# A vision tower on one core: the ends of two feed-forward stages in another order, and the last output by tiles

## The chip, the cores and the metric

The kernel runs on one core of a Trainium2 chip, in one launch. The metric is the device time of that core in microseconds. One core has five engines with a queue each, which meet only at semaphores: TensorE (products and transposes, into the eight banks of PSUM), VectorE, ScalarE, GpSimd, and SyncE, whose queue here issues the transfers.

## What is computed

A batch of 16 images becomes 1024 tokens of 192 features (16 x 64). The reference, cut to its order:

```python
x = layernorm(patches @ patch_w + patch_b) * g + b + position table
identity = x
x = gelu(x @ ff1_w + ff1_b) @ ff2_w + ff2_b          # first feed-forward
x = windowed_attention(x) @ proj_w + proj_b + identity
x = gelu(x @ ff1_w + ff1_b) @ ff2_w + ff2_b + x      # second feed-forward
h = x + quantized_attention(layernorm(x))            # 12 heads, fake_quant at each step
h = h + new_gelu(layernorm(h) @ W0 + b0) @ W1 + b1   # third feed-forward, mixed weights
```

`fake_quant` rounds a whole tensor to 127 steps of its largest magnitude, so each such step needs a maximum over everything before it.

## The kernel before

**Tiles.** The tokens lie in 8 tiles of 128 (TILES), worked on as 4 duos of two tiles (DUOS) and 2 halves of 512 tokens (HALVES). The hidden width of 768 is 6 blocks of 128 (FM).

**A feed-forward.** To keep precision with 16-bit products, each operand is split in a high and a low part. Per half: VectorE normalises a duo (`norm`), ScalarE writes its high part (`second_input`, `third_input`), VectorE the low part (`low_input`); TensorE turns the half (`stack`, two banks) and copies bring it into `xt`; then for each of the 6 blocks TensorE makes 5 products (`hidden`), ScalarE the gelu (L554), VectorE the high part of even blocks (L921) and ScalarE of odd ones (L544), VectorE the low part (L911, `split_hidden`, which counts `h_ready` up). `out_tokens` then makes a duo's output: per tile 18 products, three for each block, in one bank (L1508). VectorE adds the residual. In the second feed-forward this is `second_sum(u)`: the addition (L1179) and the statistics for the next norm (L835, L838), from which GpSimd makes the reciprocal deviation (`layer_norm_rstd`, L440 and L441). In the third it is `output(u)` (L1426), and SyncE writes the duo out (L404).

**What sets the order.** `task_list` gives one order of all uses of PSUM banks; task n has bank n mod 8, and TensorE begins a task only when the engine named by `drained` has emptied the bank eight tasks earlier. TensorE's own order is written by hand and has to agree with it. Each other engine runs its list as written. `hold_clock(n)` issues n products of no use into a bank that is free; they have line L1465.

**Around the change.** At the end of the second feed-forward TensorE's order is hidden 0 to 2 of the second half, output duo 0, hidden 3 and 4, duo 1, hidden 5, duo 2, duo 3, the first stack of the attention (`normalised_stack(0)`, lines L1479 and L1485), five clock-holding products, raw queries and keys of the first half (L1813), its raw values, the second stack. VectorE splits the six blocks of the second half with `second_sum(0)` among them, and does norm, sums and low parts of the other duos after them; then two maxima of raw features and the copy (L1234) of the second stack's other bank. The third feed-forward has the same order of blocks. In it `stacked("cT", 1)` on ScalarE copies both banks of the second stack (L530, L535) between the fourth gelu and the fifth, and GpSimd adds the output bias to the residual (L506) as soon as the last low input is there.

Of the kernel before, what the change touches and what calls it, by code (L numbers as in the profile page):

```python
# [21 lines left out]
ALU = mybir.AluOpType  # L22
# [39 lines left out]
def task_list():  # L62
# [45 lines left out]
    t += second[:3] + [("ff2b", 0)] + second[3:5] + [("ff2b", 1)] + second[5:] + [("ff2b", 2), ("ff2b", 3)]  # L108

    def raw(kind, h):  # L110
        return [(kind, h, c) for c in range(CHUNKS)]

    t += raw("aT", 0) + raw("aq", 0) + raw("ak", 0) + [("av", 0), ("av", 1)]
# [10 lines left out]
    t += second[:3] + [("ff2c", 0)] + second[3:5] + [("ff2c", 1)] + second[5:] + [("ff2c", 2), ("ff2c", 3)]  # L124
# [14 lines left out]

F16_1536 = 0x6600  # L140
# [9 lines left out]
def build_tower(nc, x, patch_w, consts, mix, rows, cols, ff1_w, ff2_w, qkv_w, proj_w,  # L150
                w_in, w_out, w_fc, w_proj, out):
    with ExitStack() as ctx:
# [169 lines left out]
        def drained(name):  # L322

            k, a, b = (name + (0, 0))[:3]
            if k == "red":
# [12 lines left out]
                "sq": ("s_exp", a + 1), "xqT": ("xiT_ready", a + 1), "back": ("x4_ready", a + 1), "cT": ("xtb_ready", 2) if (a, b) == (0, 1) else ("xt_ready", 8 + two - a),  # L338
# [3 lines left out]
        def full(eng, *name):  # L342

            eng.wait_ge(task_done, TASK[name] + 1)
            return banks[TASK[name] % BANKS]
# [9 lines left out]
        def half(h):  # L355
            return slice(h * HALF, (h + 1) * HALF)
# [15 lines left out]
        def _(sp):  # L372
# [29 lines left out]
            for u in range(DUOS):  # L402
                sp.wait_ge(s["out_ready"], u + 1)
                sp.dma_start(out[:, 2 * u:2 * u + 2, :], xr[:, 2 * u:2 * u + 2, :]).then_inc(s["dma_out"], 16)  # L404
            sp.wait_ge(s["dma_out"], 16 * DUOS)

        @block.gpsimd
        def _(pool):
# [94 lines left out]
            pool.wait_ge(s["xs3_ready"], 8)  # L503
            for u in range(DUOS):
                a = slice(2 * u, 2 * u + 2)
                pool.tensor_tensor(x1p[:, a, :], x3[:, a, :], over(b1_row[:], 2), ALU.add).then_inc(s["x4b_ready"], 1)  # L506

        @block.scalar
        def _(act):
# [283 lines left out]
            for u in (0, 1):  # L793
                third_input(u)
            bank = full(act, "cT", 0, 0)
            act.activation(xt[:, 1:3, half(0)], bank[:, :].bitcast(F16).rearrange("p (z t) -> p z t", z=2),
                           ACT.Copy).then_inc(s["xt_ready"], 1)
            for u in (2, 3):
                third_input(u)
            for h in range(HALVES):  # L800
                gelu("ff1c", h, b0_col, pm[:, 6:7], pm[:, 5:6],
                     between=lambda m: stacked("cT", 1) if (h, m) == (0, 3) else None)

        @block.vector
        def _(dve):
# [386 lines left out]
            split_hidden(pw[:, 27:28], lambda m: second_sum(0) if m == 3 else None)  # L1192

# [23 lines left out]
            norm(0, DUOS, "xn_ready")  # L1217
            second_sum(1)
            low_input(0, 0)
            normal_maxima(58, 0, 1)  # L1220
            norm(1, DUOS, "xn_ready")
            second_add(2)
            low_input(1, 0)
            second_stats(2)
            second_sum(3)
            norm(2, DUOS, "xn_ready")
            normal_maxima(59, 1, 1)
            norm(3, DUOS, "xn_ready")
            low_input(2, 0)
# [176 lines left out]

            for h in range(HALVES):
                if h == 0:
                    for u in (0, 1):
                        third_sum(u)  # L1410
                        third_stats(u)
                else:
                    third_sum(2)
                    third_sum(3)
                    bank = full(dve, "cT", 0, 1)
                    dve.tensor_copy(xt[:, 0, half(0)], bank[:, 0:HALF // 2].bitcast(F16)).then_inc(s["xtb_ready"], 1)
                    third_stats(2)
                    third_stats(3)
                for u in (2 * h, 2 * h + 1):
                    norm(u, 2 * DUOS, "xn3_ready")  # L1420
                for u in (2 * h, 2 * h + 1):
                    low_input(u, DUOS)
            def output(u):
                bank = full(dve, "ff2c", u)
                dve.wait_ge(s["x4b_ready"], u + 1)
                dve.scalar_tensor_tensor(out=duo(xr, u), in0=bank[:, 0:2 * D].rearrange("p (t n) -> p t n", t=2),  # L1426
                                         scalar=pm[:, 9:10], in1=duo(x1p, u), op0=ALU.mult,
                                         op1=ALU.add).then_inc(s["out_ready"], 1)

            split_hidden(pm[:, 5:6])  # L1430
            split_hidden(pm[:, 5:6], lambda m: output(0) if m == 3 else None)
            for u in range(1, DUOS):
                output(u)

        @block.tensor
        def _(pe):
# [87 lines left out]
            pairs = [(m, a, b) for m in range(FM) for a, b in ((0, 0), (1, 0), (0, 1))]  # L1524

            def out_tokens(stage, u, w, base):

                def hidden_ready(i, n):
                    if i == 0 and n % 3 == 0:
                        pe.wait_ge(s["h_ready"], base + FM * (u // 2) + pairs[n][0] + 1)  # L1530

                to_tokens((stage, u), u, lambda t, n: hh[:, pairs[n][1], pairs[n][0], 128 * t:128 * t + 128],
                          lambda n: w[:, pairs[n][2], pairs[n][0], :], len(pairs), hidden_ready)
# [263 lines left out]
            out_tokens("ff2b", 3, ff2_hl, 2 * FM)  # L1797

# [22 lines left out]

            pe.wait_ge(s["wq_ready"], 1)
            normalised_stack(0)
            hold_clock(5)
# [121 lines left out]
            pe.wait_ge(s["xt_ready"], 11)  # L1946
# [6 lines left out]
            out_tokens("ff2c", 3, pj_hl, 4 * FM)  # L1953
# [76 lines left out]
```

## Time and profile before

| | us |
|---|---|
| median of 3 runs (lowest, highest) | 253.26 (252.13, 254.16) |
| the profiled execution: device time | 250.33 |
| its span, first to last instruction | 248.5 |
| TensorE busy in it | 208.4 |
| VectorE busy | 199.6 |
| ScalarE busy | 138.4 |
| GpSimd busy | 53.9 |

The durations of all rows are of the one profiled execution, whose own time is the second line; its span leaves out 1.8 us around it. Busy times are of the whole span and say nothing of which engine sets a given stage.

### The profile page before, as it was taken

The page shows a single profiled execution, that of the slowest core. Times are in us where ns is not written, and L with a number is a line of the kernel's source. Part 1 is how long each engine was busy: PE and PEld are TensorE (multiplying, and loading weights), DVE is VectorE, ACT ScalarE, POOL GpSimd, SP SyncE. Part 2 cuts the span into 40 slices and gives each one's busy share as a digit, 9 for nine tenths or more (in the row PEclk, how much of TensorE's full clock was granted, in tenths as well). Part 3 has the DMA queues.
Part 4 walks back from the last instruction along what each step waited for, and adds up shares of the span by engine and source line. Part 5 has one row for each costly group of instructions (what it writes and reads, how often), then busy time and mean ns, then how long its engine had stood idle before and what let it go on. Part 6 is the DMA issues. An engine that isn't in the chain of part 4 may idle for free.

```text
span 248.5 us, 4898 instructions
## 1 busy us (share of the span) xinstructions
PE 208.4 (84%) x1945; PEld 134.2 (54%) x1945; DVE 199.6 (80%) x448; ACT 138.4 (56%) x213; POOL 53.9 (22%) x86
## 2 busy tenths in 40 slices
PE   8799989899998999798997986939668407998985
PEld 3798344436654998563777553612334203344864
DVE  1398999989898795759938999999998796889631
ACT  4005678343248677158552677979865393369420
POOL 7011300060110033030011503626450201264000
PEclk9999999999999999999999999986999955899999
DMA  7999401100000000000000000000000000000102
GB/s 233 405 371 211 132 0 29 69 0 4 0 3 1 3 3 0 3 0 3 0 0 3 1 0 3 4 0 1 3 0 3 0 0 1 0 3 0 34 16 79
DMA packets 4570, 10.05 MB, mean 40 GB/s; under 512 B 617, under 2 KB 2217, under 8 KB 4548
## 3 DMA queue, kind: packets, MB, share of 16 engines
q1 hardware_dynamic: 4116, 9.28, 11.4%
q10 hardware_dynamic: 432, 0.47, 0.5%
q8 instruction: 15, 0.25, 0.4%
q14 instruction: 7, 0.06, 0.1%
HBM read 8.96 MB, written 0.79 MB: 39 GB/s over the span
## 4 chain that ended last, share of the span: by engine, by line
DVE 40%; PE 39%; ACT 9%; issue 5%; POOL 3%; DMA 2%; SPq 0%; DVEq 0%; ACTq 0%; POOLq 0%
PE bank L1508 8%; PE bank L1519 8%; DVE hh L911 4%; PE bank L1544 3%; DVE hh L1341 3%; DVE amc L1274 3%; PE bank L1465 2%; DMA x_sb<-in_x 2%; DVE amc L1349 2%; PE bank L1716 2%; DVE stats L835 2%; POOL pt L485 2%; PE bank L1606 2%; PE bank L1628 1%; PE bank L1498 1%
## 5 line engine op out<-in xcount | busy, mean ns | idle before, releaser
L1519 PE MATMUL bank<-xt,ff_hl 128*128 128x512 f16 x120 | 27.5, 379 | 0.8 <-issue 0.5
L554 ACT ACTIVATE pt<-bank,cols_sb,pw 128x512 f32<-128x512 f32 x24 | 18.0, 772 | 9.8 <-PE bank L1519 9.7
L1465 PE MATMUL bank<-ff_hl,eye 128*128 128x512 f16 x73 | 19.7, 408 | 0.0
L911 DVE SCALAR_TENSOR_TENSOR hh<-pt,pw,hh 128x512 f16<-128x512 f32 x24 | 17.0, 746 | 3.2 <-ACT hh L544 2.8
L1519 PEld LDWEIGHTS bank<-xt,ff_hl 128*128 128x128 f16 x120 | 11.4, 98 | 14.3 <-ACT xt L530 1.0
L1498 PE MATMUL bank<-const_sb,amc 128*128 128x128 f32 x19 | 4.9, 309 | 15.5 <-DVE amc L1387 9.0
L1570 PE MATMUL bank<-wp_sb,x_sb 128*128 128x192 f32 x96 | 16.3, 328 | 1.5 <-DMA x_sb<-in_x 1.5
L1570 PEld LDWEIGHTS bank<-wp_sb,x_sb 128*128 128x128 f32 x96 | 15.7, 192 | 2.3 <-DMA wp_sb<-in_patch_w 1.8
L440 POOL TENSOR_SCALAR var_eps<-mv 128x2 f32<-128x2 f32 x12 | 3.0, 253 | 54.9 <-DVE mv L838 54.9
L1519 PE MATMUL bank<-xt,fc_hl 128*128 128x512 f16 x60 | 13.8, 380 | 1.1 <-ACT xt L535 0.9
L1508 PE MATMUL bank<-pj_hl,hh 128*128 128x192 f16 x144 | 12.5, 246 | 1.2 <-DVE hh L911 1.2
L1508 PE MATMUL bank<-ff_hl,hh 128*128 128x192 f16 x144 | 12.5, 246 | 1.2 <-DVE hh L911 1.2
L1508 PEld LDWEIGHTS bank<-ff_hl,hh 128*128 128x128 f16 x144 | 11.9, 98 | 2.2 <-DVE hh L911 1.5
L1508 PEld LDWEIGHTS bank<-pj_hl,hh 128*128 128x128 f16 x144 | 11.9, 98 | 2.2 <-DVE hh L911 1.5
L1498 PEld LDWEIGHTS bank<-const_sb,amc 128*128 128x128 f32 x19 | 2.2, 137 | 19.8 <-DVE amc L1387 9.2
L600 ACT ACTIVATE x_sb<-x_sb 128x512 f32<-128x512 f32 x12 | 7.0, 633 | 10.5 <-DVE x_sb L1039 10.5
L911 DVE SCALAR_TENSOR_TENSOR hh<-pt,pm,hh 128x512 f16<-128x512 f32 x12 | 9.9, 857 | 3.0 <-ACT hh L544 2.8
L554 ACT ACTIVATE pt<-bank,b_col,pm 128x512 f32<-128x512 f32 x12 | 8.9, 775 | 5.3 <-PE bank L1519 5.3
L566 ACT ACTIVATE vd<-xr 128x384 f16<-128x384 f32 x8 | 4.2, 523 | 12.8 <-DVE xr L844 12.8
L456 POOL TENSOR_TENSOR x_sb<-x_sb,rmax 128x512 f32<-128x512 f32 x4 | 4.2, 1044 | 32.8 <-DVE rmax L1047 32.8
L1465 PEld LDWEIGHTS bank<-ff_hl,eye 128*128 128x128 f16 x73 | 7.1, 106 | 7.4 <-issue 2.2
L1544 PE MATMUL bank<-km_all,qt 32*64 32x128 f32 x192 | 9.0, 274 | 1.1 <-ACT km_all L583 1.1
(281 smaller groups left out, 527.4 us busy)
## 6 DMA issues: line engine op xcount, KB each, us to landing
x_sb<-in_x SPq DMA_DIRECT2D x7, 384.0 KB, 8.8
wide_in<-in_ff_w SPq DMA_DIRECT2D x1, 768.0 KB, 8.3
wide_in<-in_w_fc SPq DMA_DIRECT2D x1, 768.0 KB, 4.2
out<-xr SPq DMA_DIRECT2D x4, 192.0 KB, 2.0
wp_sb<-in_patch_w SPq DMA_DIRECT2D x2, 288.0 KB, 4.1
wide_out<-in_ff_w SPq DMA_DIRECT2D x1, 576.0 KB, 11.1
win_sb<-in_w_in SPq DMA_DIRECT2D x1, 576.0 KB, 15.1
wide_out<-in_w_proj SPq DMA_DIRECT2D x1, 576.0 KB, 3.8
```

The lines of the kernel that those rows point to most:

```text
L485: pool.tensor_tensor(folded[:, i], v[:, :, 0:WIN // 2], v[:, :, WIN // 2:], ALU.add).then_inc(s["s_folded"], 1)
L554: act.activation(g32[:, n % PAIRS, :], bank[:, :], ACT.Gelu_apprx_tanh, bias=bias[:, m:m + 1], scale=scale).then_inc(s["g_ready"], 1)
L600: act.activation(v, v, ACT.Exp).then_inc(s["exp_ready"], 1)
L911: dve.scalar_tensor_tensor(out=hh[:, 1, m, half(h)], in0=g32[:, n % PAIRS, :], scalar=up, in1=hh[:, 0, m, half(h)], op0=ALU.mult, op1=ALU. ...
L1274: n = mark(dve.tensor_reduce(amc[:, 36 + k:37 + k], S[:, i:j, :], AX.XY, ALU.max, apply_absolute_value=True))
L1341: dve.tensor_tensor(s16[:, i, :].rearrange("p (a k) -> p a k", k=WIN), S[:, i, :].rearrange("p (a k) -> p a k", k=WIN), bc(rinv[:, i, :], ...
L1465: pe.matmul(banks[(at[0] + ahead) % BANKS][:, :], eye16[:], w2, start=True, stop=True)
L1498: ins = pe.transpose(bank[:, 128 * (j - a):128 * (j - a) + 128], amc[:, j:j + 1].to_broadcast([128, 128]), eye)
L1508: ins = pe.matmul(bank[:, D * i:D * i + D], lhs(2 * u + i, c), w(c), start=c == 0, stop=c == chunks - 1)
L1519: ins = pe.matmul(bank[:, :], w[:, z, c, 128 * m:128 * m + 128], xt[:, k, half(h)], start=n == 0, stop=n == len(products) - 1)
L1544: ins = pe.matmul(area, q[p, c, t0:t0 + WIN], k[p, c, :, t0:t0 + WIN], start=True, stop=offset is None)
L1570: ins = pe.matmul(bank[:, D * (t % 2):D * (t % 2) + D], x_sb[:, t, 128 * k:128 * k + 128], wp_sb[:, k, :], start=k == 0, stop=k == KP - 1)
```

## The change

1. `out_tokens`: the products of blocks 0 to 4 of both tiles of a duo come first, then the wait for block 5, then its products of both tiles.
2. Second feed-forward, VectorE: `second_sum(1)`, the norm of duo 0 and its maxima go between the splits of the second half (after the low part of block 4); the rest is put in another order, each duo's sum ahead of the maxima of the one before.
3. Second feed-forward, TensorE: duo 3 is no longer one piece. Tile 6's products, then the first stack's transposes, then tile 7's; the five clock-holding products between are dropped. `task_list` follows.
4. Third feed-forward: the second stack's larger bank is still copied by ScalarE, now after the third gelu; the other by VectorE, after the first low part.
5. GpSimd's four additions of the output bias wait for the third hidden block of the second half.
6. The third feed-forward's last duo becomes two outputs of one tile, each with bank, addition and transfer of its own (`OUTPUTS`); SyncE issues five transfers instead of four.

```diff
-    t += second[:3] + [("ff2b", 0)] + second[3:5] + [("ff2b", 1)] + second[5:] + [("ff2b", 2), ("ff2b", 3)]
+    t += second[:3] + [("ff2b", 0)] + second[3:5] + [("ff2b", 1)] + second[5:]
...
-    t += raw("aT", 0) + raw("aq", 0) + raw("ak", 0) + [("av", 0), ("av", 1)]
+    t += [("ff2b", 2)] + raw("aT", 0) + [("ff2b", 3)] + raw("aq", 0) + raw("ak", 0) + [("av", 0), ("av", 1)]
...
+OUTPUTS = [slice(2 * u, 2 * u + 2) for u in range(DUOS - 1)] + [slice(t, t + 1) for t in (TILES - 2, TILES - 1)]
...
-            for u in range(DUOS):
-                sp.wait_ge(s["out_ready"], u + 1)
-                sp.dma_start(out[:, 2 * u:2 * u + 2, :], xr[:, 2 * u:2 * u + 2, :]).then_inc(s["dma_out"], 16)
-            sp.wait_ge(s["dma_out"], 16 * DUOS)
+            for n, tiles in enumerate(OUTPUTS):
+                sp.wait_ge(s["out_ready"], n + 1)
+                sp.dma_start(out[:, tiles, :], xr[:, tiles, :]).then_inc(s["dma_out"], 16)
+            sp.wait_ge(s["dma_out"], 16 * len(OUTPUTS))
...
             pool.wait_ge(s["xs3_ready"], 8)
+            pool.wait_ge(task_done, TASK[("ff1c", 1, 2)] + 1)
...
-            bank = full(act, "cT", 0, 0)
-            act.activation(xt[:, 1:3, half(0)], bank[:, :].bitcast(F16).rearrange("p (z t) -> p z t", z=2),
-                           ACT.Copy).then_inc(s["xt_ready"], 1)
+
+            def third_stack(h):
+                bank = full(act, "cT", h, 0)
+                act.activation(xt[:, 1:3, half(h)], bank[:, :].bitcast(F16).rearrange("p (z t) -> p z t", z=2),
+                               ACT.Copy).then_inc(s["xt_ready"], 1)
+
+            third_stack(0)
...
-                     between=lambda m: stacked("cT", 1) if (h, m) == (0, 3) else None)
+                     between=lambda m: third_stack(1) if (h, m) == (0, 2) else None)
...
-            split_hidden(pw[:, 27:28], lambda m: second_sum(0) if m == 3 else None)
...
-            norm(0, DUOS, "xn_ready")
-            second_sum(1)
+            def first_half_out(m):
+                if m == 3:
+                    second_sum(0)
+                if m == 5:
+                    second_sum(1)
+                    norm(0, DUOS, "xn_ready")
+                    normal_maxima(58, 0, 1)
+
+            split_hidden(pw[:, 27:28], first_half_out)
+            norm(1, DUOS, "xn_ready")
             low_input(0, 0)
-            normal_maxima(58, 0, 1)
-            norm(1, DUOS, "xn_ready")
-            second_add(2)
             low_input(1, 0)
-            second_stats(2)
+            second_sum(2)
+            normal_maxima(59, 1, 1)
+            norm(2, DUOS, "xn_ready")
             second_sum(3)
-            norm(2, DUOS, "xn_ready")
-            normal_maxima(59, 1, 1)
+            low_input(2, 0)
             norm(3, DUOS, "xn_ready")
-            low_input(2, 0)
             low_input(3, 0)
...
+            def third_stack(h):
+                bank = full(dve, "cT", h, 1)
+                dve.tensor_copy(xt[:, 0, half(h)], bank[:, 0:HALF // 2].bitcast(F16)).then_inc(s["xtb_ready"], 1)
...
-            split_hidden(pm[:, 5:6])
+            split_hidden(pm[:, 5:6], lambda m: third_stack(1) if m == 1 else None)
             split_hidden(pm[:, 5:6], lambda m: output(0) if m == 3 else None)
-            for u in range(1, DUOS):
-                output(u)
+            for n in range(1, len(OUTPUTS)):
+                output(n)
...
+            def tile_products(area, t, w, ms, start, stop):
+
+                for m in ms:
+                    for n, (a, b) in enumerate(pairs):
+                        ins = pe.matmul(area, hh[:, a, m, 128 * t:128 * t + 128], w[:, b, m, :],
+                                        start=start and m == ms[0] and n == 0, stop=stop and m == ms[-1] and n == 2)
+                return ins
...
+                bank = begin(stage, u)
+                for i in range(2):
+                    for m in range(FM - 1):
+                        if i == 0:
+                            pe.wait_ge(s["h_ready"], base + FM * (u // 2) + m + 1)
+                        tile_products(bank[:, D * i:D * i + D], 2 * u + i, w, (m,), (i, m) == (0, 0), False)
+                pe.wait_ge(s["h_ready"], base + FM * (u // 2) + FM)
+                for i in range(2):
+                    ins = tile_products(bank[:, D * i:D * i + D], 2 * u + i, w, (FM - 1,), False, i == 1)
+                end(ins)
...
+            bank = begin("ff2b", 3, ahead=2)
+            tile_products(bank[:, 0:D], TILES - 2, ff2_hl, range(FM), True, False)
+            normalised_stack(0)
+            assert TASKS[at[0]] == ("ff2b", 3)
+            end(tile_products(bank[:, D:2 * D], TILES - 1, ff2_hl, range(FM), False, True))
             pe.wait_ge(s["wq_ready"], 1)
-            normalised_stack(0)
-            hold_clock(5)
...
-            pe.wait_ge(s["xt_ready"], 11)
+            pe.wait_ge(s["xt_ready"], 10)
+            pe.wait_ge(s["xtb_ready"], 3)
...
-            out_tokens("ff2c", 3, pj_hl, 4 * FM)
+            for n in (DUOS - 1, DUOS):
+                end(tile_products(begin("ff2c", n)[:, 0:D], OUTPUTS[n].start, pj_hl, range(FM), True, True))
```

## Rows read from the trace of the kernel before

**Rows 1.** The page, part 4: the chain that ended last, share by engine.
```profile
DVE 40%; PE 39%; ACT 9%; issue 5%; POOL 3%; DMA 2%; SPq 0%; DVEq 0%; ACTq 0%; POOLq 0%
```

**Rows 2.** Timeline, TensorE, 125 to 147: start, us, what, [idle before <- releaser].
```profile
127.89 1.24 PE L1519 MATMUL bank<-xt,ff_hl 128*128 128x512 f16 x5
...
131.60 4.88 PE L1508 MATMUL bank<-ff_hl,hh 128*128 128x192 f16 x57 [1.23 <-DVE hh L911]
136.86 0.61 PE L1479 MATMUL bank<-eye,vd 128*128 128x128 f16 x8 [0.38 <-issue]
...
139.12 2.76 PE L1813 MATMUL bank<-xt,win_q 128*96 128x512 f16 x12
...
143.07 0.62 PE L1479 MATMUL bank<-eye,vd 128*128 128x128 f16 x8 [0.20 <-DVE vd L876]
...
145.70 1.47 PE L1813 MATMUL bank<-xt,win_q 128*96 128x512 f16 x6 [0.91 <-ACT xt L689]
```

**Rows 3.** Timeline, VectorE, 126 to 147.
```profile
130.79 0.75 DVE L911 SCALAR_TENSOR_TENSOR hh<-pt,pw,hh 128x512 f16<-128x512 f32 x1 [2.78 <-ACT hh L544]
131.46 0.66 DVE L844 TENSOR_SCALAR xr<-x,mv,rstd 128x192 f32<-128x192 f32 x2
132.04 0.61 DVE L1179 SCALAR_TENSOR_TENSOR x<-bank,pw,x1p 128x384 f32<-128x384 f32 x1
...
133.34 0.25 DVE L838 BATCH_NORM_AGGREGATE mv<-stats 128x2 f32<-128x6 f32 x2
...
133.95 0.55 DVE L1203 TENSOR_REDUCE amc<-xr 128x1 f32<-128x384 f32 x1
...
141.78 1.23 DVE L876 TENSOR_TENSOR vd<-xr,vd 128x384 f16<-128x384 f32 x2
...
145.19 0.41 DVE L1234 COPY xt<-bank 128x512 f16<-128x512 f16 x1
```

**Rows 4.** Timeline, TensorE, 215 to 249.
```profile
225.52 3.41 PE L1519 MATMUL bank<-xt,fc_hl 128*128 128x512 f16 x15 [0.86 <-ACT xt L535]
...
237.94 1.40 PE L1508 MATMUL bank<-pj_hl,hh 128*128 128x192 f16 x15
240.58 4.88 PE L1508 MATMUL bank<-pj_hl,hh 128*128 128x192 f16 x57 [1.24 <-DVE hh L911]
```

**Rows 5.** Timeline, VectorE, 219 to 249: the last addition.
```profile
245.50 0.62 DVE L1426 SCALAR_TENSOR_TENSOR xr<-bank,pm,x1p 128x384 f32<-128x384 f32 x1 [2.35 <-PE bank L1508]
```

**Rows 6.** The page, part 6: queue, count, size, us to landing.
```profile
out<-xr SPq DMA_DIRECT2D x4, 192.0 KB, 2.0
```

**Rows 7.** Timeline, ScalarE, 126 to 147 and 219 to 245.
```profile
141.90 0.52 ACT L566 ACTIVATE vd<-xr 128x384 f16<-128x384 f32 x1 [0.69 <-DVE xr L844]
...
220.69 2.10 ACT L554 ACTIVATE pt<-bank,b_col,pm 128x512 f32<-128x512 f32 x3
...
227.44 0.72 ACT L544 ACTIVATE hh<-pt,pm 128x512 f16<-128x512 f32 x1
```

**Rows 8.** Timeline, GpSimd, 126 to 147.
```profile
134.19 0.71 POOL L441 TENSOR_TENSOR rstd<-var_eps,neghalf 128x2 f32<-128x2 f32 x1
```

**Rows 9.** Timeline, GpSimd, 219 to 247.
```profile
221.52 4.68 POOL L506 TENSOR_TENSOR x1p<-x,b_row 128x384 f32<-128x384 f32 x4 [2.00 <-DVE vd L876]
```

**Rows 10.** Line L921, 215 to 240: least, median, most ns.
```profile
L921 DVE TENSOR_SCALAR hh<-pt,pm x6: 475/482/1324, 221.5 to 235.0; 128x512 f16<-128x512 f32 x6
```

**Rows 11.** Groups by form, VectorE, 0 to 60: busy us, mean ns.
```profile
L853 DVE SCALAR_TENSOR_TENSOR x<-xr,mv,rows_sb 128x192 f32<-128x192 f32 x8 | 3.0, 410 | 0.1
```

**Rows 12.** Line L404, the output transfers.
```profile
DMA to landing us min/median/max: 2.0/2.0/2.0
```

**Rows 13.** Stretches: busy PE, PEld, DVE, ACT, POOL; granted clock, DMA share, GB/s.
```profile
140.00:161.00 21.00, 17.42 (x283) 11.21 (x282) 19.71 (x33) 16.93 (x31) 7.25 (x8) 1.00 0.01 2
164.00:168.00 4.00, 2.44 (x9) 0.77 (x9) 3.55 (x8) 2.67 (x4) 1.73 (x1) 0.70 0.00 0
200.00:214.00 14.00, 7.17 (x33) 3.42 (x34) 11.16 (x34) 7.52 (x12) 2.92 (x6) 0.52 0.00 1
```

More of the change, by code:

```diff
@@ L123, in task_list @@
     t += stack("cT", 0) + first[:4] + stack("cT", 1) + first[4:]
-    t += second[:3] + [("ff2c", 0)] + second[3:5] + [("ff2c", 1)] + second[5:] + [("ff2c", 2), ("ff2c", 3)]
+    t += second[:3] + [("ff2c", 0)] + second[3:5] + [("ff2c", 1)] + second[5:] + [("ff2c", 2), ("ff2c", 3), ("ff2c", 4)]
     return t
@@ L337, in drained @@
                 "ap": ("pti_ready", PAIRS * a + b + 1), "ao": (f"ao{b}_ready", a + 1), "skip": (f"ao{a}_ready", 1), "y": ("yr_ready", CHUNKS * b + a + 1),
-                "sq": ("s_exp", a + 1), "xqT": ("xiT_ready", a + 1), "back": ("x4_ready", a + 1), "cT": ("xtb_ready", 2) if (a, b) == (0, 1) else ("xt_ready", 8 + two - a),
+                "sq": ("s_exp", a + 1), "xqT": ("xiT_ready", a + 1), "back": ("x4_ready", a + 1), "cT": ("xtb_ready", a + 2) if b else ("xt_ready", 9 + a),
                 "ff1c": ("g_ready", 24 + FM * a + b + 1), "ff2c": ("out_ready", a + 1),
@@ L1414, in _ @@
                     third_sum(3)
-                    bank = full(dve, "cT", 0, 1)
-                    dve.tensor_copy(xt[:, 0, half(0)], bank[:, 0:HALF // 2].bitcast(F16)).then_inc(s["xtb_ready"], 1)
+                    third_stack(0)
                     third_stats(2)
@@ L1422, in _, with output @@
                     low_input(u, DUOS)
[L1423 to L1427, printed above, removed]
+            def output(n):
+                bank = full(dve, "ff2c", n)
+                tiles = OUTPUTS[n]
+                count = tiles.stop - tiles.start
+                dve.wait_ge(s["x4b_ready"], min(n, DUOS - 1) + 1)
+                dve.scalar_tensor_tensor(out=xr[:, tiles, :], in0=bank[:, 0:count * D].rearrange("p (t n) -> p t n", n=D),
+                                         scalar=pm[:, 9:10], in1=x1p[:, tiles, :], op0=ALU.mult,
                                          op1=ALU.add).then_inc(s["out_ready"], 1)
-            split_hidden(pm[:, 5:6])
+            split_hidden(pm[:, 5:6], lambda m: third_stack(1) if m == 1 else None)
             split_hidden(pm[:, 5:6], lambda m: output(0) if m == 3 else None)
-            for u in range(1, DUOS):
-                output(u)
+            for n in range(1, len(OUTPUTS)):
+                output(n)
         @block.tensor
@@ L1521, in hidden @@
                     end(ins)
-            pairs = [(m, a, b) for m in range(FM) for a, b in ((0, 0), (1, 0), (0, 1))]
-            def out_tokens(stage, u, w, base):
[L1528 to L1533, printed above, removed]
+            pairs = [(0, 0), (1, 0), (0, 1)]
+            def tile_products(area, t, w, ms, start, stop):
[4 more added lines that the diff above has]
+                return ins
+            def out_tokens(stage, u, w, base):
+                bank = begin(stage, u)
[8 more added lines that the diff above has]
+                end(ins)
             def scores(stage, h, q, k, pairs=range(PAIRS), offset=None):
@@ L1796, in _ @@
             out_tokens("ff2b", 2, ff2_hl, 2 * FM)
-            out_tokens("ff2b", 3, ff2_hl, 2 * FM)
             terms = [(0, 0), (1, 1), (1, 2)]
```

## The prediction

> **What bounds the kernel now.** I read the chain of waits first, since shares of busy time average stages with different limits. It is made of VectorE work and TensorE work in almost equal parts [rows 1], so the question is which of the two ends last in the two places that the change touches: the end of the second feed-forward (128 to 146 us) and the third feed-forward (215 to 248.5 us). For each I then read TensorE's timeline with its idle time, then that of the engine it waits for.
>
> In the first place TensorE ends the last hidden block at 129.13, does 15 products of tile 4, and stands 1.23 us until the split of that block [rows 2]. VectorE stands 2.78 us before that split, then works with little rest up to the low parts of duos 2 and 3, which end at 143.01 [rows 3]. TensorE is through with its own queue at 142.87 and starts the second stack at 143.07, at VectorE's word [rows 2]. So VectorE's queue sets this place: work taken off it counts, and TensorE's 1.23 us alone would count for nothing.
>
> In the third feed-forward it is TensorE. It goes through but for two holes: 0.86 us before the second half's hidden blocks, released by ScalarE's copy of the turned input, and 1.24 us before the last 57 products, released by the split of the last block [rows 4]. After its end come one addition of 0.62 us [rows 5] and one transfer, 2.0 us to landing [rows 6].
>
> **The change part by part.**
> 1. *Norm inside the splits (VectorE).* second_sum(1), norm(0) and the maxima of duo 0 move ahead of the last split, into the 2.78 us hole. They cost 1.55 (132.04 to 133.59), 0.66 and 0.55 [rows 3], together 2.76. The hole opens at 128.01 and TensorE ends duo 1's products a few hundredths later, so they end at about 130.85 and the split starts at 130.9 instead of 130.79: 0.1 lost. From there I walk the new order with these durations. The split takes 0.75, to 131.65; norm(1) to 132.3; low(0) and low(1), 0.6 each by the pair at 141.78, to 133.5 (ScalarE's high part of duo 1, 0.52 [rows 7], runs beside low(0)); sum(2) to 135.05; the maxima to 135.6. Then norm(2) waits for GpSimd: in the trace from the end of the statistics at 133.59 to the end of rstd at 134.90 it was 1.31 us [rows 3, 8], so 136.35, a new hole of 0.75. norm(2) to 137.0, sum(3) to 138.55, low(2) to 139.15, rstd at 139.85 (a hole of 0.7), norm(3) to 140.5, ScalarE's 0.52 to 141.05, low(3) to 141.65. Against 143.01 that is **1.4 us** earlier. Bounds: 0.8 if the two holes grow by 0.3 us each, 2.2 if the hops come down towards the 0.71 us of rstd alone. I take 1.4, the value of this stage's own rows. Behind low(3) the order is unchanged: two feature maxima, then the copy at 145.19 that releases TensorE at 145.70 [rows 2, 3].
> 2. *Block order and transposes between the tiles (TensorE).* 57 products take 4.88 us [rows 4], 0.085 each. Tile 5's first 15 now stand ahead of the wait for block 5, about 1.25 us of work into the 1.23 us hole. Then six products to about 132.2 and tile 6 (18 products, 1.5 us) to 133.7. The stack needs VectorE's low(1) at 133.5, so it starts at 133.7 instead of 136.86; its 1.0 us of transposes are followed by tile 7 to 136.25, and ScalarE's two copies run beside tile 7. The first raw products start at about 136.3 instead of 139.12 [rows 2]; the five clock-holding products of that gap drop out. Of these 2.8 us nothing reaches the end by itself: the queue then waits for low(3) at 141.65, after an idle of about 1.4 us. I count it at nothing; but TensorE's own queue, which ended at 142.87, would have held the stack there, so it is what lets part 1 through.
> 3. *Third stack split between ScalarE and VectorE.* ScalarE drops the copy that released TensorE at 225.52, and does the other right after the third gelu, which ends at 222.79 [rows 7]: to about 223.8. VectorE's copy of 0.41 us [rows 3] runs behind its first low part. Both are done before TensorE ends its ten products at 224.66 (225.52 less the idle), so the hole goes: **0.86 us** (bounds 0 and 0.86). Behind ScalarE's copy are queued high(1) and gelus 3 to 5, the first up to 1 us later; behind VectorE's one hi and one low part. Their reader is output duo 0, which needs block 5 at about 224.66 + 3.41 + 30 x 0.083 = 230.5 [rows 4]; ScalarE is through with high(5) at 228.16 now [rows 7] and no later then, as one copy less makes up for the order.
> 4. *Block order in the third feed-forward.* 15 products of tile 5 go ahead of the wait into the hole: **1.24 us**, all of the hole [rows 4]. Lower bound 1.0, if the split comes 0.2 us late.
> 5. *GpSimd's additions later.* They are last in GpSimd's queue; nothing waits behind them. Now they run at 221.5 to 226.2 [rows 9], and a hi part that takes 0.48 us takes up to 1.32 there [rows 10]. They move to behind the third block of the second half, about 228.0 to 232.8, and the slowing moves along: four operations of VectorE at about 1.35 each. I walk it: low(0,5) from 228.15 to 229.5 (TensorE asks at 230.5), hi and low of block 0 to 232.2, hi of block 2 to 232.9, two low parts of 0.75 to 234.4, output(0) to 235.0, hi and two low parts to 237.0. TensorE asks for that last one, block 4, at about 238.3. So 1.3 us of cover: counted at nothing, and at up to 1.2 us if the cover is gone. The additions themselves are ready long before outputs 1 to 4. The Trainium skill (GPSIMD Engine Reference, Key points) says that GpSimd shares its SBUF interfaces with VectorE, with contention for instructions in a two-port mode or with two SBUF inputs; by it output(0), with one SBUF input, isn't slowed, and the sum stays.
> 6. *End by tiles.* The last two tiles have banks, additions and transfers of their own. The last addition is 128x192 instead of 128x384: 0.62 becomes about the 0.41 of the nearest operation of that width [rows 11], **0.2 us**. The last transfer is 96 KB instead of 192 KB. No row shows that size at an idle queue; bounds are 0 (all of the 2.0 us fixed) and 1.0 (all of it proportional). I take **0.2**, nearer to fixed, since all four transfers took 2.0 us, whatever ran beside them [rows 12]. SP issues five instead of four; the fourth lands about when the fifth is issued. The Trainium skill (DMA: Bandwidth & Descriptors, Latency and other measured facts) puts most of a fixed cost of about 2 us down to the round trip of the receipt; by that the sum would be 0.2 less.
>
> Sum: 1.4 + 0.86 + 1.24 + 0.2 + 0.2 = 3.9 us. The profiled execution took 250.33 (span 248.5); it becomes 246.4, span 244.6. It was a quick one: the median is 253.26, 2.9 above. I take the same 3.9 off it: **249.3 us**.
>
> **The rivals.**
> - *The middle gain stays away.* norm(2) and norm(3) now each wait for GpSimd with less queued between them; if the hops, the sums and ScalarE's part run a little longer, low(3) comes at 143 after all. For it: two new holes by my own walk. Against: the moved 2.76 us fit a hole that the trace shows. Gain 2.5: 250.8.
> - *The additions collide.* If their slowing delays VectorE by 1.3 us more than in my walk, block 4 holds TensorE, and up to 1.2 us come back: 250.5. For it: 1.32 against 0.48. Against: in the trace the same slowing lies on operations that TensorE didn't wait for, as ScalarE released both ends of that stretch.
> - *The clock falls in the middle (slower).* Five clock-holding products go and TensorE idles 1.4 us before the second stack. The granted clock was 1.00 from 140 to 161, 0.70 in 164 to 168, and 0.52 from 200 to 214, where TensorE was busy half of the time [rows 13]. If it fell at 141 to the 1.2 GHz level and stayed as long as in that second stretch, to 154 or so, the stack costs 1.0 more, the raw products of 2.8 us another 2.8, the reduction and the first scores some 1.2: 5.0, net 1.1 slower, 254.4. It decides from where the low stretch outlasts some 10 us. Against: between 128 and 141 TensorE would be busier than now. The Trainium skill (TensorE: Matmul & The Clock Gate, The HAM clock gate) has the throttled state as the default that only activity releases; that speaks against dropping such products, and the rows agree for holes much longer than this one.
> - *More than forecast.* The last transfer scales with its size and GpSimd's hops are short: 1.2 more, 248.1.
> - *It does nothing that shows*, because TensorE's or VectorE's order has a wait that I don't see: 253.
>
> **How the numbers follow.** Forecast 0.62, middle away 0.14, collision 0.08, clock 0.05, more 0.07, nothing 0.04. The three runs before spread over 2 us, more than any term here, so a median may lie 0.7 off by itself; under 1% (2.5 us) can't be told from no change. Range 247.4 to 251.2: from "more" to "middle away", with that spread. Faster by over 1% means under 250.7: the forecast, "more", most of the collision and some of the first rival, 0.80. Slower by over 1% needs a worse clock than I priced: 0.04.
>
> **What would show it.** Right: TensorE's idle before the products of block 5 gone in both places; the second stack at about 141.7 and VectorE's copy behind it at 143.8; the hidden blocks of the second half starting without a wait; slow hi and low parts at 228 to 233 and none at 221 to 226; 2.7 us instead of 3.1 from TensorE's end to the end of the span. Wrong: a granted clock under 1 before 155, the second stack at 143, or the products of the second half waiting for low parts queued behind output(0).

## The result, and the profile after

The changed kernel took 248.80 us (median of 6 runs, 247.65 to 249.89), the kernel before beside it 253.71 (252.13 to 254.79). The ratio is 0.987 with an interval of 0.982 to 0.991: 3.4 us faster (2.3 to 4.5), where 3.9 was forecast. The two medians alone lie 4.9 us apart, which is more than that interval allows, and no run here settles which is nearer; I go by the ratio. The profiled execution took 247.65, its span is 245.9 against 248.5. Some executions of either kernel are over 1.5% longer at a lower granted clock: all ratios leave them out, and as the traces of experiments 8 and 10 are of such executions, only distances within a stage are read from those two.

TensorE at the end of the second feed-forward, after the change (timeline, columns as in [rows 2]):

```profile
128.40 1.24 PE L1535 MATMUL bank<-xt,ff_hl 128*128 128x512 f16 x5
129.48 4.79 PE L1546 MATMUL bank<-ff_hl,hh 128*128 128x192 f16 x54
134.11 0.61 PE L1495 MATMUL bank<-eye,vd 128*128 128x128 f16 x8
...
135.00 1.66 PE L1546 MATMUL bank<-ff_hl,hh 128*128 128x192 f16 x18
136.52 2.76 PE L1839 MATMUL bank<-xt,win_q 128*96 128x512 f16 x12
...
142.77 0.95 PE L1495 MATMUL bank<-eye,vd 128*128 128x128 f16 x8 [2.50 <-DVE vd L882]
...
145.48 3.17 PE L1839 MATMUL bank<-xt,win_q 128*96 128x512 f16 x12
```

The hole of 1.23 us in [rows 2] is gone. But this execution was already 0.51 us late at the last hidden block (its end is 129.64, before 129.13), a difference that arose at the start, where TensorE waited for images until 8.17 instead of 7.68. So I measure every middle stage from that block's end, which I call H. The second stack began at H + 13.94 before and at H + 13.13 after: 0.8 us gained, not 1.4. The raw products behind it, which start 0.1 to 0.2 us after VectorE's copy, came at H + 16.57 before and H + 15.84 after. TensorE stands idle for 2.5 us ahead of the stack, not for 1.4.

VectorE and GpSimd in the same stage, after the change:

```profile
131.31 0.75 DVE L917 SCALAR_TENSOR_TENSOR hh<-pt,pw,hh 128x512 f16<-128x512 f32 x1
...
136.40 0.67 DVE L850 TENSOR_SCALAR xr<-x,mv,rstd 128x192 f32<-128x192 f32 x2 [0.70 <-POOL rstd L442]
...
139.88 1.68 DVE L850 TENSOR_SCALAR xr<-x,mv,rstd 128x192 f32<-128x192 f32 x2 [0.91 <-POOL rstd L442]
142.16 0.56 DVE L882 TENSOR_TENSOR vd<-xr,vd 128x384 f16<-128x384 f32 x1 [0.59 <-ACT vd L568]
```

```profile
139.79 1.38 POOL L467 MEMSET ff_hl<- 128x1536 f32 x1
```

The last split lies 1.67 after H, as before (130.79 - 129.13 = 1.66): moving 2.76 us into the hole cost nothing. Both new holes for GpSimd are there (0.70, 0.91; forecast 0.75, 0.7). What is off is one norm of two tiles, norm(3): 1.68 us instead of 0.67, and GpSimd clears a buffer just then. The rest of the walk ran early: norm(3) began at H + 10.24, where the walk had it at 139.85, H + 10.72.

The kernel before has the same pair, in the timelines of VectorE and GpSimd:

```profile
140.18 1.69 DVE L844 TENSOR_SCALAR xr<-x,mv,rstd 128x192 f32<-128x192 f32 x2 [0.15 <-POOL rstd L441]
```

```profile
140.09 1.38 POOL L466 MEMSET ff_hl<- 128x1536 f32 x1
```

The granted clock after the change (stretches; the figure ahead of the DMA share):

```profile
140.00:142.50 2.50, 0.28 (x4) 0.05 (x1) 1.91 (x3) 0.90 (x2) 1.17 (x1) 1.00 0.01 3
143.00:146.00 3.00, 3.00 (x21) 1.54 (x19) 3.00 (x5) 1.87 (x4) 0.00 (x0) 0.50 0.00 0
157.00:163.00 6.00, 6.00 (x114) 3.88 (x107) 6.00 (x6) 5.97 (x12) 2.79 (x2) 0.50 0.02 4
198.00:214.00 16.00, 7.34 (x32) 3.45 (x33) 12.59 (x37) 9.51 (x15) 3.41 (x8) 0.50 0.00 1
```

Before, it was 1.00 from 140 to 161 [rows 13]. Now TensorE falls to 1.2 GHz right behind the idle time, and once more at 157, while it is fully busy.

The third feed-forward, TensorE, then VectorE, then GpSimd, then two lines of the page's part 6:

```profile
222.49 5.57 PE L1535 MATMUL bank<-xt,fc_hl 128*128 128x512 f16 x25
227.90 3.13 PE L1546 MATMUL bank<-pj_hl,hh 128*128 128x192 f16 x36
...
235.99 1.24 PE L1535 MATMUL bank<-xt,fc_hl 128*128 128x512 f16 x5
237.07 6.28 PE L1546 MATMUL bank<-pj_hl,hh 128*128 128x192 f16 x72
```

```profile
222.83 0.42 DVE L1418 COPY xt<-bank 128x512 f16<-128x512 f16 x1
...
228.55 1.22 DVE L927 TENSOR_SCALAR hh<-pt,pm 128x512 f16<-128x512 f32 x1
...
243.39 0.42 DVE L1442 SCALAR_TENSOR_TENSOR xr<-bank,pm,x1p 128x192 f32<-128x192 f32 x1 [1.07 <-PE bank L1546]
```

```profile
228.23 4.94 POOL L508 TENSOR_TENSOR x1p<-x,b_row 128x384 f32<-128x384 f32 x4 [8.55 <-PE bank L1535]
```

```profile
out<-xr SPq DMA_DIRECT2D x3, 192.0 KB, 2.0
out<-xr SPq DMA_DIRECT2D x2, 96.0 KB, 1.6
```

Both holes of [rows 4] are closed; the last 72 products run in one piece of 6.28 us, where 15 and 57 took from 237.94 to 245.46, 7.52. The last addition takes 0.42 instead of 0.62 and the last transfer lands after 1.6 instead of 2.0.

Where the span's 2.6 us came from, by differences of the same events in the two traces, in us (less is a gain): up to H +0.51; H to the second stack -0.81; from there to the reduction of the raw values +0.50 and on to that of the scores +0.61, both with TensorE at half clock in part of the stretch; to the reduction before the third norm -0.99, where the kernel before had its own low stretch; to the third stage's first stack +0.33; from there to the end -2.75. The sum is -2.60.

### The profile page after: what moved, and what is told of

Read it like the earlier page. It is cut to its first block, busy times and chain, and to the rows that moved or that the text cites. A ratio compares the mean times of both kernels' runs of the same rounds, so it can differ in the third digit from the quotient of the medians.

```text
span 245.9 us, 4890 instructions
## 1 busy us (share of the span) xinstructions
PE 209.9 (85%) x1940; PEld 136.5 (56%) x1940; DVE 200.4 (81%) x450; ACT 138.0 (56%) x212; POOL 54.6 (22%) x86
## 4 chain that ended last, share of the span: by engine, by line
DVE 44%; PE 41%; ACT 5%; issue 4%; DMA 2%; POOL 1%; SPq 0%; DVEq 0%; POOLq 0%
PE bank L1535 9%; PE bank L1546 7%; DVE hh L917 3%; PE bank L1572 3%; DVE hh L1350 3%; PE bank L1481 3%; DVE amc L1283 3%; DVE rmax L1289 3%; DMA x_sb<-in_x 2%; DVE amc L1358 2%; DVE rsum L1321 2%; PE bank L1744 2%; DVE stats L841 2%; PE bank L1524 2%; PE bank L1634 2%
## 5 line engine op out<-in xcount | busy, mean ns | idle before, releaser
L1481 PE MATMUL bank<-ff_hl,eye 128*128 128x512 f16 x68 | 21.3, 461 | 0.0
L1598 PE MATMUL bank<-wp_sb,x_sb 128*128 128x192 f32 x96 | 16.9, 336 | 1.4 <-DMA x_sb<-in_x 1.4
L1598 PEld LDWEIGHTS bank<-wp_sb,x_sb 128*128 128x128 f32 x96 | 16.3, 198 | 2.2 <-DMA wp_sb<-in_patch_w 1.7
```

What stands on the lines that cost most here:

```text
L1481: pe.matmul(banks[(at[0] + ahead) % BANKS][:, :], eye16[:], w2, start=True, stop=True)
L1598: ins = pe.matmul(bank[:, D * (t % 2):D * (t % 2) + D], x_sb[:, t, 128 * k:128 * k + 128], wp_sb[:, k, :], start=k == 0, stop=k == KP - 1)
```

## The experiments

Ratios are to the kernel before, run beside them on the same chip; the changed kernel's is 0.987. All edits but one start from the changed kernel. Few of the parts can be told apart by these ratios, so most readings rest on distances in the traces, one execution each. H is always the end of the last hidden block of the same trace.

**1. Only the third feed-forward's part.** The second one goes back to the old order (`task_list`, VectorE's list, TensorE's order with `hold_clock(5)`).

```diff
-            split_hidden(pw[:, 27:28], first_half_out)
+            split_hidden(pw[:, 27:28], lambda m: second_sum(0) if m == 3 else None)
...
+            out_tokens_old("ff2b", 3, ff2_hl, 2 * FM)
...
+            normalised_stack(0)
+            hold_clock(5)
```

> The third feed-forward's part alone (GpSimd's additions later, third stack split, block order, end by tiles); the second feed-forward as before. If the parts add as the traces of before and after show them (1.0 + 1.24 + 0.5), it takes 2.7 us off, ratio 0.989, and all of the change's gain is here or nearly. If the middle holds its 0.8 us up to the end, the whole change stays 0.8 us (0.3%) ahead of this one. If the middle's gain is lost to the clock, this one is as fast as the whole change or faster.

Measured: 0.988 (0.985 to 0.992), 3.0 us. So by the ratios nearly all of the change's gain is here. The second stack is back at H + 13.95.

**2. Only the second feed-forward's part.**

```diff
-            pool.wait_ge(task_done, TASK[("ff1c", 1, 2)] + 1)
...
-                     between=lambda m: third_stack(1) if (h, m) == (0, 2) else None)
+                     between=lambda m: stacked("cT", 1) if (h, m) == (0, 3) else None)
...
-            for n in (DUOS - 1, DUOS):
-                end(tile_products(begin("ff2c", n)[:, 0:D], OUTPUTS[n].start, pj_hl, range(FM), True, True))
+            out_tokens_old("ff2c", 3, pj_hl, 4 * FM)
```

> The second feed-forward's part alone; the third as before. The forecast's 1.4 us would be a ratio of 0.9945, the 0.8 us that the trace shows at the second stack 0.997; if the granted clock takes it back, 1.000. In its profile the second stack starts 13.1 us after the last hidden block's end (13.9 before), after 2.5 us of idle of TensorE, and the clock falls to half around 143 in some phases.

Measured: 0.998 (0.994 to 1.002). The stack is at H + 13.12 again and the clock falls behind the 2.49 us of idle time again. A gain of 0.8 us would be 0.997, none 1.000; the interval holds both, and the forecast's 0.9945 just.

**3. The clearing moved late.** GpSimd's clearing of 128x1536, whose reader comes some 20 us later, waits for the last low part.

```diff
             pool.wait_ge(task_done, TASK[("ff1b", 1, FM - 1)] + 1)
+            pool.wait_ge(s["xs3_ready"], 4)
             pool.memset(ff1_hl[:].bitcast(F32), 0.0).then_inc(s["vdi_zero"], 1)
```

> The changed kernel, with GpSimd's clearing of 128x1536 moved behind the last low part. Theory: the norm of duo 3 takes 1.68 us for its two tiles instead of 0.66 because that clearing (1.38 us) runs beside it; this term was missed in the forecast. Then the norm takes 0.66, the second stack starts 12.1 us after the last hidden block's end instead of 13.1, and the time falls by 1.0 us (ratio to before 0.4% lower than the changed kernel's). Rival: the norm is slow of itself or waits for something else; then it stays at 1.68 and nothing moves.

VectorE and TensorE in its trace (H is 130.50):

```profile
140.73 0.67 DVE L851 TENSOR_SCALAR xr<-x,mv,rstd 128x192 f32<-128x192 f32 x2 [0.90 <-POOL rstd L442]
```

```profile
142.60 0.62 PE L1496 MATMUL bank<-eye,vd 128*128 128x128 f16 x8 [1.47 <-DVE vd L883]
...
145.23 2.76 PE L1840 MATMUL bank<-xt,win_q 128*96 128x512 f16 x12 [0.91 <-ACT xt L692]
```

The norm takes 0.67, the stack starts at H + 12.10, 1.03 earlier, and the second raw products at H + 14.73, 1.1 earlier. The clearing now runs from 142.67 to 144.05 beside VectorE's two feature maxima, which take 1.21 and 1.20 us, as without it. The ratio is 0.981 (0.976 to 0.987), the median 247.23. The theory holds in each number of the stage; the intervals of 0.981 and 0.987 overlap, so of the end time it is shown only that it doesn't contradict.

**4. Holding products in the idle time.**

```diff
             raw_v(0)
+            hold_clock(8)
             normalised_stack(1)
```

> The changed kernel with 8 clock-holding products in TensorE's idle time of 2.5 us ahead of the second stack. If the idle time lets the clock fall (it was 0.50 from 143 to 146 and from 156.6 to 163.4 after the change, 1.00 before it), the clock stays up in 140 to 164 and the time falls by 0.3 to 0.8 us. If the fall comes from elsewhere, the low stretches stay and the time is the same.

In its trace (H is 128.41) TensorE, around the second stack and at the reduction of the raw values:

```profile
138.88 1.89 PE L1481 MATMUL bank<-ff_hl,eye 128*128 128x512 f16 x8
141.53 0.62 PE L1495 MATMUL bank<-eye,vd 128*128 128x128 f16 x8 [0.76 <-DVE vd L882]
...
144.15 2.76 PE L1839 MATMUL bank<-xt,win_q 128*96 128x512 f16 x12 [0.91 <-ACT xt L691]
...
149.97 0.32 PE L1514 MATMUL bank<-const_sb,amc 128*128 128x128 f32 x1 [1.31 <-DVE amc L1252]
```

The stack is at H + 13.12 as in the changed kernel; the granted clock is 1.00 up to 164. The reduction is at H + 21.56, where the changed kernel had H + 22.07 (151.71): the low stretch cost 0.5 us there. Ratio 0.984 (0.981 to 0.988), median 247.40, which doesn't tell it from the changed kernel.

That the holding products kept the clock up is not shown, though. Experiment 7 below has the changed kernel's order in this stage and no such products. In its trace (H is 129.20), TensorE, and a stretch with the clock, columns as in [rows 13]:

```profile
142.33 0.62 PE L1494 MATMUL bank<-eye,vd 128*128 128x128 f16 x8 [2.49 <-DVE vd L881]
...
150.78 0.54 PE L1513 MATMUL bank<-const_sb,amc 128*128 128x128 f32 x3 [1.31 <-DVE amc L1251]
```

```profile
142.00:150.00 8.00, 6.23 (x47) 3.69 (x47) 7.62 (x12) 6.39 (x12) 0.00 (x0) 1.00 0.01 2
```

Behind 2.49 us of idle time the clock stayed at 1.00 and the reduction came at H + 21.58. Five traces have this idle time (the changed kernel, experiments 2, 7, 8 and 9); in four of them the clock fell between 142 and 147, in this one it didn't. In the other nine, with at most 1.5 us there, it didn't fall in that place. So the idle time makes the fall likely, and its price of 0.5 us holds by two traces; whether it falls differs from one execution to the next.

**5. VectorE's new order with TensorE's old one.** The edit of experiment 1 on TensorE's side and in `task_list` alone.

> The changed kernel with TensorE's old order in the second feed-forward (no block order, no transposes between tiles, the five clock-holding products back), VectorE's new order kept. The forecast said that TensorE's own queue, which ended at 142.87 before (13.7 us after the last hidden block), would then hold the second stack. Then the stack starts 13.7 us after that block's end instead of 13.1, with idle time of TensorE near 0, and the time is 0.6 us above the changed kernel's. If VectorE alone sets it, the stack comes at 13.1 in this one too.

TensorE, H = 130.27:

```profile
132.75 4.88 PE L1546 MATMUL bank<-ff_hl,hh 128*128 128x192 f16 x57 [1.23 <-DVE hh L917]
...
142.32 1.15 PE L1524 MATMUL bank<-win_q,xt 128*128 128x192 f16 x12
143.54 0.62 PE L1495 MATMUL bank<-eye,vd 128*128 128x128 f16 x8
...
146.17 2.76 PE L1850 MATMUL bank<-xt,win_q 128*96 128x512 f16 x12 [0.91 <-ACT xt L691]
```

The hole of 1.23 us is back and TensorE has no idle time ahead of the stack, but the stack is at H + 13.27 and the second raw products at H + 15.90, where the changed kernel has 13.13 and 15.84. Ratio 0.988 (0.983 to 0.992). So here the block order, the transposes between the tiles and the dropped products of the middle bring 0.1 us. That is with the clearing beside norm(3): TensorE's old queue ends at 143.47, H + 13.20, so with the clearing late it would hold back the stack, which comes at H + 12.10 in experiment 3. Those two edits together were not run. VectorE's earlier low parts had also taken away the 0.38 us that TensorE stood before the first stack [rows 2], which I had left in its queue.

**6. The clearing late in the kernel before**, the same one line there.

> The kernel before with GpSimd's clearing behind the last low part, alone. The norm of duo 3 takes 0.67 instead of 1.69 here too. If TensorE's own queue is the cover that the forecast named, the second stack comes only 0.2 us earlier (13.7 instead of 13.9 after the last hidden block) and the time doesn't move; if VectorE alone sets the stack, it comes 1.0 earlier.

TensorE, H = 129.64:

```profile
143.22 0.61 PE L1480 MATMUL bank<-eye,vd 128*128 128x128 f16 x8
...
145.41 2.76 PE L1814 MATMUL bank<-xt,win_q 128*96 128x512 f16 x12 [0.49 <-ACT xt L690]
```

The stack is at H + 13.58, held by TensorE as the forecast had it, 0.36 earlier than before. But the second raw products are at H + 15.77 instead of H + 16.57: VectorE goes on with its two maxima meanwhile, and its copy, not the stack, is what they wait for. One line thus buys in that stage as much as the whole reordering of the second feed-forward (15.84), and the two don't replace each other: both together, in experiment 3, have H + 14.73. Over the kernel it shows nothing: 1.000 (0.997 to 1.003). In this trace too the clock was at half for most of 157 to 164, which can account for it; that isn't shown.

**7 to 9. The parts of the third feed-forward, one undone at a time.** First GpSimd's additions early again:

```diff
-            pool.wait_ge(task_done, TASK[("ff1c", 1, 2)] + 1)
```

> The changed kernel without the wait that puts GpSimd's additions later; they run at 221 to 226 again. Forecast's view: the slowing of VectorE's hi and low parts (0.48 to about 1.3 us) has cover in either place, so the time is the changed kernel's within 0.2 us and TensorE has no idle time from 222 to its end in either. Rival: with the stack copy now on VectorE behind the first low part, additions that run there delay that copy by some 1.6 us, to about 224.6, the end of TensorE's ten products, so TensorE waits up to 0.2 to 0.8 us before the second half's hidden blocks.

VectorE and TensorE:

```profile
221.56 1.31 DVE L926 TENSOR_SCALAR hh<-pt,pm 128x512 f16<-128x512 f32 x1
222.91 1.37 DVE L916 SCALAR_TENSOR_TENSOR hh<-pt,pm,hh 128x512 f16<-128x512 f32 x1
224.20 0.41 DVE L1417 COPY xt<-bank 128x512 f16<-128x512 f16 x1
```

```profile
222.40 5.70 PE L1534 MATMUL bank<-xt,fc_hl 128*128 128x512 f16 x25
...
229.26 2.15 PE L1545 MATMUL bank<-pj_hl,hh 128*128 128x192 f16 x24 [0.16 <-DVE hh L916]
...
236.38 1.24 PE L1534 MATMUL bank<-xt,fc_hl 128*128 128x512 f16 x5
```

The copy ends at 224.61 instead of 223.25 and TensorE's 25 products take 5.70 instead of 5.57; then output duo 0 waits for a low part. From 222.40 to the last hidden block it is 13.98 us, in the changed kernel 13.50. So the later additions are worth 0.5 us once the copy is on VectorE. The rival that I wrote beside the forecast's view has the copy's end right (224.6), but only 0.13 of the 0.48 us lies where it said, before the second half's hidden blocks; the rest is lost in output duo 0, which waits for low parts queued behind the copy. Ratio 0.984 (0.978 to 0.989), which by itself tells nothing.

Then the end by duo:

```diff
-OUTPUTS = [slice(2 * u, 2 * u + 2) for u in range(DUOS - 1)] + [slice(t, t + 1) for t in (TILES - 2, TILES - 1)]
+OUTPUTS = [slice(2 * u, 2 * u + 2) for u in range(DUOS)]
...
-            for n in (DUOS - 1, DUOS):
-                end(tile_products(begin("ff2c", n)[:, 0:D], OUTPUTS[n].start, pj_hl, range(FM), True, True))
+            out_tokens("ff2c", 3, pj_hl, 4 * FM)
```

> The changed kernel with the last output as one duo again: one bank, one addition of 128x384, one transfer of 192 KB. Forecast's view: 0.4 us more between TensorE's end and the end of the span (0.2 addition, 0.2 transfer), 3.0 instead of 2.6; if the transfer's time is fixed, 0.2 us; if it were proportional, 1.2.

TensorE ends at 247.51 and the span at 250.6: 3.1 us between them, in the changed kernel 2.55 (243.35 to 245.9). The end by tiles is worth 0.54, of it 0.2 the addition (0.62 to 0.42) and 0.4 the transfer (2.0 to 1.6). Ratio 0.983 (0.978 to 0.988).

Then both copies on ScalarE after the fourth gelu, the middle line of experiment 2's edit, with VectorE's copy dropped and TensorE's wait changed to match:

> The changed kernel with both copies of the third stage's second stack on ScalarE after the fourth gelu, as before. Forecast's view: the hole of 0.86 us before the second half's hidden blocks comes back, somewhat longer (about 1.0, as the change took 1.0 us off that stretch), and the time is 0.9 us above the changed kernel's. Rival: without GpSimd's additions beside it VectorE and with it ScalarE are ahead there, so the hole is smaller, 0.5 or less.

```profile
221.84 2.33 PE L1535 MATMUL bank<-xt,fc_hl 128*128 128x512 f16 x10
225.03 3.41 PE L1535 MATMUL bank<-xt,fc_hl 128*128 128x512 f16 x15 [0.86 <-ACT xt L537]
...
236.38 1.24 PE L1535 MATMUL bank<-xt,fc_hl 128*128 128x512 f16 x5
```

The hole of 0.86 us is back to the hundredth, and the stretch takes 14.54 us instead of 13.50, 1.04 more: the hole, and about 0.17 by which two runs of products (2.33 and 3.41) are longer than one of 25 (5.57). VectorE being ahead without the additions makes no difference to it. Ratio 0.984 (0.978 to 0.990). By their ratios these three kernels, each with a part undone, would be faster than the changed one (0.987). The traces say the opposite: parts of this size are below what ratios of different comparisons can rank.

**10 to 12. Towards a better version.** The clearing late with 5 holding products ahead of the second stack:

> The changed kernel with the clearing late and 5 clock-holding products ahead of the second stack. If the two gains are separate (the norm's 1.0 us and a clock that stays up in 140 to 164), about 1.5 us under the changed kernel, ratio to before 0.980; if the holding products only work against the longer idle that the clearing made, no better than the late clearing alone (0.9814).

0.979 (0.975 to 0.984), median 247.02. The stack is at H + 12.10 and the clock 1.00 from 128 to 166. The interval overlaps experiment 3's, so a gain by the holding products isn't shown. Then more holding products around the next reduction:

```diff
             spread("xn")
-            hold_clock(3)
+            hold_clock(8)
             spread("qkv")
-            hold_clock(8)
+            hold_clock(12)
```

> The same with 8 instead of 3 and 12 instead of 8 clock-holding products around the reduction after the raw products, where TensorE stands 1.3 and 1.1 us. If low activity there is what let the clock fall at 156 to 158 during the scores, the clock is 1.00 from 140 to 160 and the time is 0.3 to 0.6 us under the run without them; if not, no change, or longer by holding products that run into a low stretch.

0.981 (0.977 to 0.985), median 246.52. The clock is up to 165. So it was in experiments 4, 7 and 10 without them, so these add nothing that is shown; the low stretch lies at 165 to 169 instead. Last, with `hold_clock(12)` instead of 15 ahead of the third feed-forward:

> The kernel with the late clearing and more holding products, now with 12 instead of 15 of them ahead of the third feed-forward. At half clock one takes 0.43 us, so 15 of them reach up to 0.4 us past VectorE's low part that the first stack needs; 12 end before it. If that overlap costs, the time falls by up to 0.4 us; if the last three are what brings the clock up before the hidden blocks, they start at half clock and the time rises by 1 us or more.

0.975 (0.971 to 0.979), median 246.40, the fastest of all. Its clock, in a stretch that experiment 11's holding products were meant to keep up:

```profile
156.50:159.50 3.00, 3.00 (x15) 1.14 (x10) 3.00 (x4) 3.00 (x8) 1.20 (x1) 0.50 0.00 0
```

With them in, and with TensorE standing for no more than 0.3 us at a time between 149 and 154, the clock fell all the same. Its holding products and first stack, then those of the changed kernel:

```profile
208.43 3.92 PE L1482 MATMUL bank<-ff_hl,eye 128*128 128x512 f16 x12
213.75 0.61 PE L1496 MATMUL bank<-eye,vd 128*128 128x128 f16 x8 [1.40 <-issue]
```

```profile
209.72 5.80 PE L1481 MATMUL bank<-ff_hl,eye 128*128 128x512 f16 x15
215.36 0.61 PE L1495 MATMUL bank<-eye,vd 128*128 128x128 f16 x8
```

From the start of the products before them (207.13; 208.41) to the stack it is 6.62 and 6.95 us: where the clock came up late, 15 of them reach 0.3 us past VectorE. With 15 and an early clock it was 6.62 to 6.63 too (experiments 3, 4, 7, 10 and 11). Whether the 12 gain over the 15 is open: the medians differ by 0.1 us, and the ratio's step from 0.981 goes with a slower kernel before in that comparison (252.97 instead of 251.60).

## Why the prediction held, point by point

- *VectorE sets the end of the second feed-forward: right; the size of part 1, 1.4 us, was wrong.* It measured 0.8. The term mis-sized is norm(3), taken at 0.65 us by the norms in [rows 3]. There GpSimd's clearing (1.38 us) runs beside it and makes it 1.69; the trace of before had that very value, in the row at 140.18 of the timeline from which [rows 3] were taken. I had listed who waits in GpSimd's queue, but not what else that queue would start when the last rstd was done. Experiment 3 takes the clearing away and the stage gains 1.03 more. The miss is smaller than that, 0.6, only because the walk up to norm(3) was 0.5 us too slow; without the clearing the part would have brought 1.8.
- *Part 2 lets part 1 through: wrong for the gain that came.* With TensorE's old order the stack comes 0.14 later and the second raw products 0.06 later (experiment 5). Its queue was shorter by the wait before the first stack, and what ends last is VectorE's copy behind the maxima, not the stack (experiment 6). It was counted at nothing, so the sum is not hurt. For a stack at H + 12.10, with the clearing away, the old queue would end 1.1 us too late, so there the forecast's argument should hold; that wasn't run.
- *The clock rival: its mechanism came, at another price.* I gave it 0.05 and a low stretch until 154. With 2.5 us of idle time instead of 1.4 the clock did fall in the changed kernel's trace, for 3.3 us, and cost 0.5 us up to the reduction (experiments 4 and 7); in the trace of experiment 7 it stayed up behind the same idle time. A second fall at 157 let the holding products of the scores run 0.66 us past VectorE's maximum (164.04 to 164.70). That second fall isn't the change's: experiment 6, which has the old order throughout, shows it too. The kernel before pays a similar stretch later, so no slower kernel came of it. The forecast should have held a share of the 0.5 us in the sum.
- *Part 3: 0.86 forecast, 1.04 measured* (experiment 9); *part 4: 1.24 forecast, 1.24 in the trace* (7.52 to 6.28), not tried by itself.
- *Part 5 at nothing: half right.* The slowing moved as walked (1.21 to 1.36 us at 228.5 to 232.3), and block 4's low part ended at 236.6, before the 238.3 at which TensorE was to ask for it. But I compared the new place only with the cover there, not with what the old one would do to the new copy: 0.5 us (experiment 7). So part 3 has its 1.04 only together with part 5. The sentence on output(0) stays open: in every trace here it ran after the additions had ended, so none shows whether they would slow it.
- *Part 6: 0.2 + 0.2 forecast, 0.2 + 0.4 measured* (0.54 in all, experiment 8). The bound of nothing for the transfer does not hold: half the bytes took a fifth off, 2.0 to 1.6. The Trainium skill (DMA: Bandwidth & Descriptors, Latency and other measured facts) puts most of a cost of about 2 us down to the receipt; I had taken the whole 2.0 us for such a cost in the lower figure, and these traces show at least 0.4 of it to go with the size.

By the parts the sum is 0.8 + 1.04 + 1.24 + 0.54 = 3.6 instead of 3.9, less about 0.5 for the clock where it falls, so 3.1 to 3.6; 3.4 was measured. That the total came so near is in part luck: the middle brought 0.6 less than forecast and its price in clock was left out, while the third feed-forward brought 0.3 more. And experiments 1 and 2 say that of the measured gain 3.0 us are the third feed-forward's and that the second's can't be told from nothing; their ratios multiplied give 0.986.

## What to carry to other kernels

When work is pulled earlier in one queue, look at what the other engines do beside the operation in its new place, and above all at one-off work (a clearing, an addition) that another queue starts on the same event: here moving one such instruction, whose result is wanted only some 20 us later, bought as much in its stage as the reordering. An operation that takes 2.5 times its siblings' time in the trace of before is to be explained before its siblings' mean goes into a sum. And work moved off TensorE's wait leaves idle time elsewhere: see what the granted clock does there, in more than one execution, and measure each stage from a common event, as single executions here differ by more than most of the parts.

## What the runs showed of the hardware

- A norm of two tiles (128x192, from and to SBUF) took 0.67 us alone and 1.68 beside GpSimd's clearing, in every trace where they met; a hi part took 0.48 alone and 1.2 to 1.3 beside GpSimd's additions, a low part 0.75 and 1.37; VectorE's copy out of PSUM took 0.42 and 0.41 (experiment 7), and its maxima over 96x1024 took 1.21 and 1.20 beside the clearing (experiment 3).
- TensorE's granted clock fell to the 1.2 GHz level behind 2.5 us of idle time in four of five traces that had it (the changed kernel, experiments 2, 8 and 9; not experiment 7), and not behind 0.4 to 1.5 us (experiments 3, 4, 10, 11 and 12). It also fell at 156 to 157, while TensorE was fully busy, in the changed kernel and experiments 3, 5, 6, 9 and 12 (and at 160 in experiment 8, whose trace runs 3 us later). Before that TensorE had stood twice for over 1 us between 150 and 155 in the changed kernel's trace; experiment 4 has the same idle times there and no fall, and experiment 12 has a fall behind idle times of 0.3 us at most, so idle time alone doesn't decide it.
- A transfer of 192 KB from SBUF landed 2.0 us after its issue, one of 96 KB after 1.6.
